# Writing out the sequence loops, padding every tensor to 128 bytes, and splitting one weight semaphore in a three-block kernel

**Profiler page.** How to read it: one execution, slowest core, us unless ns; L and a number is a source line. 1 busy time by engine, 2 the same in 40 slices (tenths; PEclk the granted TensorE clock), 3 DMA queues, 4 the chain that set the end, 5 groups by cost and what they waited for, 6 DMA issues and landing times. The chain is left out here.

```text
span 3416.7 us, 55319 instructions
## 1 busy us (share of the span) xinstructions
PE 3292.2 (96%) x18976; PEld 2596.4 (76%) x18976; DVE 1684.4 (49%) x3698; ACT 1264.3 (37%) x3138; POOL 988.0 (29%) x851
## 2 busy tenths in 40 slices
PE   7999998999999989999999989999999899999998
PEld 5777776777777778787888867777777787878886
DVE  4565666666666643233233266666666433233331
ACT  4455455555555511111111155555554111111111
POOL 2121115444444471000000054444444811011110
PEclk9999999999999999999999999999999999999999
DMA  2111221000000130000000110000002311111100
GB/s 89 63 54 47 71 72 64 26 27 26 26 29 26 54 105 32 32 31 32 31 31 14 42 56 26 27 29 27 26 26 57 102 31 32 31 32 31 31 13 13
DMA packets 106007, 137.61 MB, mean 40 GB/s; under 512 B 21994, under 2 KB 50650, under 8 KB 105708
## 3 DMA queue, kind: packets, MB, share of 16 engines
q1 hardware_dynamic: 101100, 125.29, 11.0%
q0 software_dynamic: 4608, 8.39, 1.7%
HBM read 83.33 MB, written 50.33 MB: 39 GB/s over the span
## 5 line engine op out<-in xcount | busy, mean ns | idle before, releaser
L19 PE MATMUL up_mlp<-hT_hi_mlp,w_hi_mlp 128*128 128x512 f32 (+1 forms) x1408 | 553.2, 393 | 14.5 <-DVEq L1559 7.6
L1574 DVE SCALAR_TENSOR_TENSOR u_mlp<-up_mlp,b_col_shared,gelu_mlp 128x512 f32<-128x512 f32 (+1 forms) x176 | 132.1, 750 | 874.9 <-ACT gelu_mlp L1508 874.9
L21 PE MATMUL up_mlp<-hT_hi_mlp,w_lo_mlp 128*128 128x512 f32 (+1 forms) x1408 | 550.9, 391 | 0.0
L20 PE MATMUL up_mlp<-hT_lo_mlp,w_hi_mlp 128*128 128x512 f32 (+1 forms) x1408 | 550.9, 391 | 0.0
L1508 ACT ACTIVATE gelu_mlp<-up_mlp,b_col_shared 128x512 f32<-128x512 f32 (+1 forms) x176 | 121.3, 689 | 985.9 <-PE up_mlp L21 985.8
L1081 ACT ACTIVATE early_att<-early_att,low_att 128x384 f32<-128x384 f32 (+2 forms) x512 | 273.3, 534 | 210.6 <-DVE low_att L1156 156.4
L1156 DVE CUSTOM_DVE_ANT_0 early_att<-s_bank_att,mask_att,rnorm_att 128x384 f32<-128x384 f32 (+2 forms) x512 | 247.4, 514 | 192.1 <-PE s_bank_att L991 178.3
L19 PE MATMUL gen_att<-w_hi_att,hT_hi_att 128*128 128x512 f32 x768 | 318.5, 415 | 5.8 <-DVE hT_lo_att L1124 2.9
L19 PEld LDWEIGHTS up_mlp<-hT_hi_mlp,w_hi_mlp 128*128 128x128 f32 (+1 forms) x1408 | 261.2, 186 | 81.6 <-DVE hT_lo_mlp L1566 12.4
L898 POOL TENSOR_TENSOR stage_shared<-stage_shared,tab_att 128x512 f32<-128x512 f32 x128 | 168.4, 1316 | 527.7 <-ACT stage_shared L1059 527.7
L21 PEld LDWEIGHTS up_mlp<-hT_hi_mlp,w_lo_mlp 128*128 128x128 f32 (+1 forms) x1408 | 261.2, 186 | 60.8
(11 more groups left out here) (178 smaller groups left out, 6148.0 us busy)
## 6 DMA issues: line engine op xcount, KB each, us to landing
stage_shared<-in_L_ffn_w_dram SPq DMA_DIRECT2D x60, 256.0 KB, 3.5
x_cross<-in_x_dram SPq DMA_DIRECT2D x8, 1024.0 KB, 5.8
out_dram<-x_cross SPq DMA_DIRECT2D x32, 256.0 KB, 2.1
z<-z_cross SPq DMA_DIRECT2D x32, 256.0 KB, 2.1
rows_shared<-z SPq DMA_DIRECT2D x8, 1024.0 KB, 5.8
z_att<-z SPq DMA_DIRECT2D x8, 1024.0 KB, 5.6
y<-rows_shared SPq DMA_DIRECT2D x32, 256.0 KB, 2.1
y<-z_att SPq DMA_DIRECT2D x32, 256.0 KB, 2.0
```

Of the source, the lines that this page charges most:

```text
L19: pe.matmul(out, lhs_hi, rhs_hi, start=first, stop=False)
L20: pe.matmul(out, lhs_hi, rhs_lo, start=False, stop=False)
L21: return pe.matmul(out, lhs_lo, rhs_hi, start=False, stop=last)
L1574: dve.scalar_tensor_tensor(out=u[0:r, :], in0=bank[pair_of(p, place(c, last))][0:r, :], scalar=b1_col[0:r, 0, c:c + 1], in1=gelu[0:r, :], ...
```

**Old kernel.**

| what | value |
|---|---|
| median time | 3418.68 us |
| the profiled execution: its time, and its span | 3418.37 us, 3416.7 us |
| TensorE busy | 3292.2 us, 96% of the span |
| TensorE weight load busy | 2596.4 us, 76% |
| VectorE, ScalarE, GpSimd busy | 1684.4, 1264.3, 988.0 us |
| MLP of layer 0: starts of the first store of sequences 0 to 7 | 1312.98, 1405.64, 1499.81, 1592.50, 1688.31, 1781.00, 1873.39, 1962.58 us |
| the steps between them | 92.66, 94.17, 92.69, 95.81, 92.69, 92.39, 89.19 us |
| cross attention: the steps between the first result stores | 59.89, 64.27, 59.56, 63.61, 59.54, 59.21, 52.71 us |
| attention of layer 0: the same | 82.64, 84.35, 82.65, 85.15, 82.64, 82.56, 82.90 us |

**Task.**

```python
x = x + xattn(layernorm(x), ctx, mask)        # 16 heads, 77 context rows per sequence
z = layernorm(x)
for l in range(2):
    h = shift_token(z)                        # second half of the columns moves down by one token
    q, k, v = split(h @ wqkv[l], 3)           # 8 heads of 64
    q, k = rotary_xpos(l2norm(q) * q_scale[l], l2norm(k) * k_scale[l])
    z = z + local_attention(q, k, v) @ wo[l]
    h = layernorm(shift_token(z)) * ln_g[l] + ln_b[l]
    a, g = split(h @ w1[l] + b1[l], 2)        # hidden width 1365
    z = z + (a * gelu(g)) @ w2[l] + b2[l]
out = x + z
```

**Modification.** Four things change. `over_sequences` writes out all eight sequences. Every tensor in SBUF is followed by as much padding as brings its length to a multiple of 128 bytes; to make room, the cross-attention bias row moves into a shared tile, and the next block's first load waits until it has been read. The attention's transposed tile has 512 columns per group, and the shift by one token is made where the tile is written. In the MLP the semaphore `w_ready` becomes `w1_ready` (up weights) and `w2_ready` (down weights), and GpSimd finishes the up weights of a chunk before its down weights.

```diff
 def over_sequences(eng, count, step):
-    with eng.Fori(0, count // 2 - 1) as pair:
-        step(pair * 2, 0, 2)
-        step(pair * 2 + 1, 1, 2)
-    step(count - 2, 0, 1)
-    step(count - 1, 1, 0)
+    for n in range(count):
+        step(n, n % 2, min(2, count - 1 - n))
+
+def whole_lines(nc, ctx, name, shape, dt=FP32):
+    tensor = ctx.enter_context(nc.sbuf_tensor(name, shape, dt))
+    held = int(np.prod(shape[1:])) * {FP32: 4, F32R: 4, BF16: 2}.get(dt, 1)
+    held = -(-held // 32) * 32
+    if held % LINE:
+        ctx.enter_context(nc.sbuf_tensor(f"{name}_rest", [P, (LINE - held % LINE) // 4], FP32))
+    return tensor
...
-        bv_row, bo_row = shared["rows"][:, 1, :], sb("bo_row", [P, D])
+        bv_row, bo_row = shared["rows"][:, 1, :], shared["rows"][:, 2, :]
...
+                sp.wait_ge(bo_added, NS * J)
                 rows_of_first_sequence(sp, shared, z_dram, ahead_in)
...
-        hT_hi, hT_lo = sb("hT_hi", [P, K, S + 1], F32R), sb("hT_lo", [P, K, S + 1], F32R)
+        hT_hi, hT_lo = sb("hT_hi", [P, K, S], F32R), sb("hT_lo", [P, K, S], F32R)
...
-                        first = 1 + j * P if k < K // 2 else j * P
-                        t = slice(first, first + P)
+                        t = slice(j * P, (j + 1) * P)
...
-                    act.activation(hT_hi[:, j, 1:S + 1], src[:, :], ACT.Copy).then_inc(hT_hi_done, 1)
+                    late = 0 if j < K // 2 else 1
+                    act.activation(hT_hi[:, j, late:S], src[:, 0:S - late], ACT.Copy).then_inc(hT_hi_done, 1)
...
-                pool.tensor_scalar(hi1, raw1, 1.0, 0.0, ALU.mult, ALU.add).then_inc(w_part, 1)
-                pool.tensor_scalar(hi2, raw2, 1.0, 0.0, ALU.mult, ALU.add).then_inc(w_part, 1)
-                pool.wait_ge(w_part, 3 * c + 2)
-                pool.tensor_tensor(w1_lo[:, c, :, :, 0:r], raw1, hi1.bitcast(FP32), ALU.subtract).then_inc(w_part, 1)
-                pool.wait_ge(w_part, 3 * c + 3)
-                pool.tensor_tensor(w2_lo[0:r, c, :], raw2, hi2.bitcast(FP32), ALU.subtract).then_inc(w_ready, 1)
+                pool.tensor_scalar(hi1, raw1, 1.0, 0.0, ALU.mult, ALU.add).then_inc(w1_part, 1)
+                pool.wait_ge(w1_part, c + 1)
+                pool.tensor_tensor(w1_lo[:, c, :, :, 0:r], raw1, hi1.bitcast(FP32), ALU.subtract).then_inc(w1_ready, 1)
+                pool.tensor_scalar(hi2, raw2, 1.0, 0.0, ALU.mult, ALU.add).then_inc(w2_part, 1)
+                pool.wait_ge(w2_part, c + 1)
+                pool.wait_ge(w1_ready, c + 1)
+                pool.tensor_tensor(w2_lo[0:r, c, :], raw2, hi2.bitcast(FP32), ALU.subtract).then_inc(w2_ready, 1)
...
-                pe.wait_ge(w_ready, c + 1)
+                pe.wait_ge(w1_ready, c + 1)
...
                 pe.wait_ge(u_lo_done, n * C + (c + 2))
+                pe.wait_ge(w2_ready, c + 1)
```

More of the change, by code:

```diff
@@ L3 @@
 import concourse.bass as bass
+import numpy as np
 from concourse import mybir
 P = 128
+LINE = 128
 LN_EPS = 1e-5
@@ L37, in over_sequences @@
 def over_sequences(eng, count, step):
-    with eng.Fori(0, count // 2 - 1) as pair:
-        step(pair * 2, 0, 2)
-        step(pair * 2 + 1, 1, 2)
-    step(count - 2, 0, 1)
-    step(count - 1, 1, 0)
+    for n in range(count):
[7 more added lines that the diff above has]
+    return tensor
 def make_constants(nc, ctx):
-    ident = ctx.enter_context(nc.sbuf_tensor("ident", [P, P], FP32))
-    minus_half = ctx.enter_context(nc.sbuf_tensor("minus_half", [P, 16], FP32))
-    eps = ctx.enter_context(nc.sbuf_tensor("eps", [P, 4], FP32))
+    ident, minus_half, eps = (whole_lines(nc, ctx, name, [P, width])
+                              for name, width in (("ident", P), ("minus_half", 16), ("eps", 4)))
     waits_passed = ctx.enter_context(nc.semaphore("waits_passed"))
@@ L67, in rope_tables @@
 def rope_tables(tokens, head_dim, window=256, qk_scale=8.0):
-    import numpy as np
     half = np.arange(0, head_dim, 2, dtype=np.float32)
@@ L192, in sb @@
         def sb(name, shape, dt=FP32):
-            return ctx.enter_context(nc.sbuf_tensor(f"{name}_cross", shape, dt))
+            return whole_lines(nc, ctx, f"{name}_cross", shape, dt)
         def ps(name):
@@ L735, in sb @@
         def sb(name, shape, dt=FP32):
-            return ctx.enter_context(nc.sbuf_tensor(f"{name}_att{layer}", shape, dt))
+            return whole_lines(nc, ctx, f"{name}_att{layer}", shape, dt)
         def ps(name):
@@ L868, in _ @@
         def _(pool):
-            pool.memset(hT_hi[:, :, 0:1].bitcast(FP32), 0.0).then_inc(edge_zero, 1)
-            pool.memset(hT_lo[:, :, 0:1].bitcast(FP32), 0.0).then_inc(edge_zero, 1)
+            pool.memset(hT_hi[:, K // 2:K, 0:1].bitcast(FP32), 0.0).then_inc(edge_zero, 1)
+            pool.memset(hT_lo[:, K // 2:K, 0:1].bitcast(FP32), 0.0).then_inc(edge_zero, 1)
             pool.tensor_scalar(w_hi[:, 0, :, :], w_raw[0], 1.0, 0.0, ALU.mult, ALU.add).then_inc(w_q_hi_done, 1)
@@ L1122, in consume @@
                 if kind == "Th":
+                    late = 0 if j < K // 2 else 1
                     dve.wait_ge(hT_hi_done, n * K + (j + 1))
-                    dve.tensor_tensor(hT_lo[:, j, 1:S + 1], src[:, :], hT_hi[:, j, 1:S + 1].bitcast(FP32), ALU.subtract)\
+                    dve.tensor_tensor(hT_lo[:, j, late:S], src[:, 0:S - late], hT_hi[:, j, late:S].bitcast(FP32), ALU.subtract)\
                        .then_inc(gen_free[g % 2], 1)
@@ L1279, in sb @@
         def sb(name, shape, dt=FP32):
-            return ctx.enter_context(nc.sbuf_tensor(f"{name}_mlp{layer}", shape, dt))
+            return whole_lines(nc, ctx, f"{name}_mlp{layer}", shape, dt)
         def sem(name):
@@ L1307, in mlp_block @@
         w_in, y_in = [sem("w_in0"), sem("w_in1")], [sem("y_in0"), sem("y_in1")]
-        w_part, w_ready = sem("w_part"), sem("w_ready")
+        w1_part, w2_part, w1_ready, w2_ready = sem("w1_part"), sem("w2_part"), sem("w1_ready"), sem("w2_ready")
         ahead_in, first_full = sem("ahead_in"), sem("first_full")
@@ L1348, in weights @@
                 if c >= 2:
-                    sp.wait_ge(w_ready, c - 1)
+                    sp.wait_ge(w2_ready, c - 1)
                 mlp_weights(sp, shared, w1, w2, layer, c, rows[c], w_in[c % 2])
@@ L1543, in transposed @@
                 else:
-                    dve.wait_ge(w_ready, C)
+                    dve.wait_ge(w2_ready, C)
                 for k in range(K):
@@ L1623, in cross_attention_and_two_local_layers @@
         J, D = x.shape[1] // P, x.shape[2]
-        shared = {name: ctx.enter_context(nc.sbuf_tensor(f"{name}_shared", shape, dt)) for name, shape, dt in (
+        shared = {name: whole_lines(nc, ctx, f"{name}_shared", shape, dt) for name, shape, dt in (
             ("stage", [P, 2 * D * D // P], FP32), ("rows", [P, J, D], FP32), ("rows_prev", [P, J, D // 2], FP32),
```

**Outcome.** Run time went down by 1.0%.

The changed kernel took 3381.78 us (median of four runs, 3380.21 to 3385.36) against 3418.74 us for the kernel before: a ratio of 0.9899, with a 95% interval of 0.9887 to 0.9912. By the medians that is 37.0 us, by the ratio 34.5 us.

The account below looks back on a forecast made before the run. TensorE was taken to bound the kernel, busy 3292.2 of 3416.7 us. From 3418.7 us, 26 for jumps back, 4 for straight code's pace and 5 for placement came off: about 3384 us, 8 times in 10 between 3362 and 3400.

Parts of the forecast that it names:

- The placement: Attention and MLP matmuls: half of a 6 ns difference comes from where operands lie; some 8 us, counted as 5 us.
- the cost of a jump: Steps holding a jump back in cross attention, attentions and MLPs: about 9 + 8.5 + 9 = 26 us, removed by writing out.
- the steps that were already written out: All blocks: straight code runs at the loop's pace or up to 0.3 us faster, adding perhaps 4 us.
- The term that looks too large: Two MLPs: steps of 94.17 and 95.81 against 92.69 us cost 1.5 and 3.1 us, twice, about 9 us.
- The term that looks too small: Attention's 513-column tile: matmuls at 397 ns against the MLP's 391, half from operand placement; 5 us counted.
- The rival: Six former loop steps per block: straight code fetched anew, some 52 us, near 3470 us; slower by over 0.2%: 0.03.

**Why the prediction was right.**

**The main cause.** The gain comes mainly from taking away the jumps back to the loop's head. With the sequences written out and nothing else changed, the kernel went from 3415.28 to 3391.12 us (ratio 0.9925, 0.9909 to 0.9942): 25.6 of the 34.5 us that the ratio of the whole change, 0.9899, stands for. The placement (the padding and the tile of 512 columns), with the loop and the single semaphore kept, gave 7.9 us (ratio 0.9977), and the split semaphore nothing (1.0001). The parts add up to 33.5 us.

**How it was forecast.** The prediction read the cost of a jump from the stores: in each block the second and fourth step from one sequence's first store to the next one's, which hold a jump, were 1.5 to 4.7 us longer than the others. It summed these to 26 us, added 4 us because the steps that were already written out ran a little faster, and 5 us for the placement, and came to 3384 us; 3381.78 was measured. Writing out was thus put at 30 us and gave 25.6 (19.8 to 31.1 by the interval), the placement at 5 us and gave 7.9 (4.4 to 11.3). The mechanism was right; that the sum came out so near is partly luck, because one part fell short of its forecast and the other went beyond it. The reading was right, because such a step holds everything that a jump costs: the standing engine, whoever waits for it, and the slower clock behind it. TensorE's own waits alone would have given far less. In cross attention TensorE waited 2.72 us for ScalarE, but the step was 4.7 us longer.

**Whose jump it was.** The prediction spoke of seams (the places where a loop jumps back) on TensorE's path and left open which engine makes them. The runs tie them to more than one. With ScalarE alone written out, the kernel gained 10.3 us (ratio 0.997), and cross attention's steps of 64.27 and 63.61 us fell to 60.16 and 60.02. With TensorE alone written out, it gained 3.1 us (ratio 0.9991, 0.9981 to 1.0001), and the MLP's seams went (92.66 us throughout) while attention's stayed. In attention VectorE stood 2.5 to 2.7 us at each seam, in those two kernels as in the kernel before, and neither TensorE's nor ScalarE's writing-out removed that seam. With all engines written out it was gone: the steps were all 82.7 to 82.9 us, and VectorE's waits of over 2 us without a releaser too. The two single engines give 13.4 of the 25.6 us. VectorE alone was not written out, nor GpSimd or the engine that issues the DMAs, so the other 12 us are put down to no single engine by a run, and VectorE's part rests on these waits.

**The term that looks too large.** The MLP's four seams were put at 9 us, from layer 0's steps of 94.17 and 95.81 against 92.69 us, counted twice. In layer 1 of the same execution these steps were 94.14 and 93.81 us, so its four seams were 7.2 us. The step of 95.81 us was no typical one: behind its gap of 1.23 us the granted clock was 0.57 for 4 us. In the four other kernels that keep TensorE's loop, layer 0's seam steps were 93.47 to 94.07 us, about 1 to 1.5 us longer than their neighbours; by these, four seams are an estimated 5 us.

**The term that looks too small.** The placement was put at 5 us and gave 7.9 us. Its main part is in attention: with the tile of 512 columns in place of 513 and nothing else, the kernel gained 6.2 us (ratio 0.9982), the first step, inside a pass, went from 82.64 to 82.22 us, and the matmuls with the low weights from 397 to 394 ns. The MLP's matmuls stayed at 390 to 392 ns. The prediction granted half of the 6 ns between attention's and the MLP's matmuls to the placement. In the changed kernel both products with a low part fell by these 3 ns, with the tile alone only one of the two. The prediction also counted half as many output matmuls as matmuls of q, k and v; they are 768 against 2304, a third, and the tile alone left them at 395 to 396 ns.

**The rival.** Straight code might have paid a stall at every former loop step and ended near 3470 us. It did not: with the sequences written out and nothing else changed, the kernel fetched fewer packets of instructions, 155 and 88 on the two queues against 181 and 118. Its former seam steps in attention and in the MLP were like their neighbours, and in cross attention they were 60.08 and 59.47 us against 59.2, so 0.9 us at most is left. The Trainium skill, page "Runtime: NRT & Kernel Launch", section "Instruction fetch mechanics", says that the sequencer fetches the next block while it runs the current one, and that "Prefetch is purely sequential". The trace agrees: straight code ran at pace, and a jump made the engine stand. The same section of the Trainium skill gives the blocks as 16 KiB. On TensorE's queue 2.97 MB in 181 packets are 16.4 KB each, which agrees, but on the other queue 0.97 MB in 118 packets are 8.2 KB each.

**What to carry to other kernels.**

In a hardware loop whose engines are closely coupled, compare the step that holds the jump with a step inside the pass: the difference is the price of the jump with all that follows, and it is on the path even where the engine that jumps is far from busy (ScalarE was busy for 37% of the span). Writing out pays per jump, and here the shortest steps won most: some 4 us for each of cross attention's jumps, about 2 us for each of attention's, 1 to 1.5 us for each of the MLP's. Where matmuls read slices of a tile whose rows have an odd length, try to make the shift where the tile is written, so that the slices start on a regular grid; here that gave 6.2 us.

**What had not been expected of the hardware.**

- At a jump the engines stood for different times: ScalarE 6.2 us in cross attention and 6.9 us at one jump of the second attention, VectorE 2.5 to 2.7 us in attention, TensorE 1.2 us in the MLP. Not all of it is added time: at the same place of cross attention in the changed kernel ScalarE waits 3.27 us for TensorE. How it divides between the jump and the fetch behind it was not measured.
- A loop made ScalarE load a function table of 1.28 us in every pass of three of the five blocks: ten loads in the kernel before, four in the written-out one. Their share of the gain was not measured.
- A stall of 2.72 us was followed by about 5 us at half TensorE's clock (0.50 in the windows from 168 to 174 us). In the MLP of the kernel before, a stall of 1.24 us was followed by the full clock at one seam, and one of 1.23 us by 0.57 for 4 us at the next.
- With rows of 513 elements half of the tile's slices started at an odd element; with rows of 512 none does, and one of the two low-part products of q, k and v went from 397 to 394 ns, the other to 396. Which of the two, the odd start or the row's length, does it was not tried.
